# A decoder layer: small sums of routing, biases and norms moved from VectorE to GpSimd, with a new order of the work

## The chip, the cores and the metric

The kernel runs on one core of one Trainium2 chip. The core has five engines, each with an instruction queue of its own that is worked off strictly in order: PE (TensorE, matmuls and transposes into PSUM), DVE (VectorE), ACT (ScalarE), POOL (GpSimd) and SP (SyncE, here for DMAs alone). The engines are tied together by semaphores only. The metric is device microseconds of one execution; lower is better.

## The reference

All tensors are fp32: x is 32 sequences of 64 tokens, 128 wide. Three blocks follow each other, each with a residual and a layer norm:

```python
aiv = x @ W_aiv                                   # 128 -> 3 * 1024
a = sigmoid(a_proj + decay_bias); i = sigmoid(i_proj)
u = sqrt(max(1 - a*a, 1e-8)) * (i * v)
h = scan over the 64 tokens: decays a, inputs u   # with clamps at 1e-10
x = layernorm(x + h @ W_mix + b_mix)

x = layernorm(x + (softmax(q k' / sqrt(8) + mask) v) @ Wp.T + bp)   # 16 heads, keys = values = ctx

logits = x @ routing_W.T + expert_bias            # 8 experts
act = sqrt(softplus(logits)); top 2 of 8; combine = act at the two, else 0
y = silu(x @ sW1 + sb1) @ sW2 + sb2 + sum_e combine_e * (silu(x @ rW1_e + rb1_e) @ rW2_e + rb2_e)
x = layernorm(x + y)
```

## The kernel before, in words

The 2048 tokens are 16 tiles of 128. Four tiles make a group g (0 to 3), the unit of the scan block and of attention. The last block and its norms work on five chunks c: chunks 0 to 2 are whole groups, chunks 3 and 4 are the two halves of the last group.

Scan block, for each group and each of 8 column blocks ct: PE projects a, i and v (`project_a`, `project_i`, `project_v`, L500). ACT makes the gates (`gate_a` L1039, `gate_i` L1048, `gate_square` L1058, `gate_sqrt` L1064). POOL clamps a (`clamp`, L350). DVE makes i times v (`gate_input`, L1555), a running product of a (`decay`, a scan, L1564), the scaled input (`root_input` L1573, `limit` L1582) and the state (`state`, a scan, L1589). PE mixes the states (L519).

Attention, for each group: scores on PE (L551, L557), `score_max` (L1600) and `shift` (L1610) on DVE, the exponential on ACT (L1070), transposes of the probabilities (L569), values (L583), `attend` on DVE (L1623, L1627), the output projection.

Expert block, for each chunk: `hidden` (L635) and silu (L1148); beside it the routing. DVE's `route_logits` adds the bias and finds the two best experts. ACT takes an exponential; DVE's `route_log` makes from it the terms of an exact log(1 + e), with a reciprocal (L1712), and picks the two experts (L1715 to L1718); ACT takes the logarithm; DVE's `route_softplus` puts the softplus together; ACT takes the root; DVE's `route_combine` makes the coefficients and divides each into three bf16 parts. PE turns (`turn_cf`, L642) and spreads them (`spread_cf`, L651), DVE weighs the hidden values with them (`weigh`, L1760), PE multiplies out (`experts_out`, L672), DVE adds the residual (L1674).

Two bias rows, bp and b2, are divided into three bf16 parts, so that bf16 matmuls add them nearly exactly (`split`, eight DVE instructions each, L1527 to L1532).

Each norm: DVE takes statistics (L1636, L1642) and two small sums (`ve`, variance plus epsilon, L1644; `less`, minus the mean, L1645); POOL raises to the power -1/2 (L358) and multiplies (`drop`, L361); ACT applies both (L1114).

Nothing schedules at run time. The order of each engine's calls is written out at the end of its block, and the table BANKS gives the PSUM bank of each product. ACT's order has its table loads as calls of their own (`table`, 57 of them).

## Time and profile before

| | us |
|---|---|
| median of 3 runs | 283.19 (282.25 to 283.36) |
| the profiled execution, whole | 282.77 |
| its span (first to last instruction) | 281.0 |
| DVE busy | 254.6 (91%) |
| PE busy | 250.8 (89%) |
| ACT busy | 232.8 (83%) |
| POOL busy | 59.0 (21%) |

Times in rows are microseconds from the start of the span. A busy share is an average over stages with different limits, so the rows below cut the span where the work changes. Matmuls are pipelined and their ends are modelled, so a busy PE is not a PE at its peak. PEclk is the clock granted to TensorE as a share of 2.4 GHz.

### The profile page before, as it was taken

How to read it: one execution, taken by the hardware profiler on the slowest of the kernel's cores; microseconds unless marked ns; L12 is line 12 of the kernel's file. 1: busy time of each engine (PE TensorE's matmuls, PEld its weight loads, DVE VectorE, ACT ScalarE, POOL GpSimd, SP SyncE). 2: the span in 40 equal slices, each digit the busy share in tenths (PEclk: the TensorE clock that was granted, in tenths of full speed). 3: DMA queues.
4: the chain of work that ended last, by engine and by line, in shares of the span. 5: the costliest groups of instructions: out<-in, count | busy, mean ns of one | idle time of the engine just before them, and what ended most of it. 6: DMA issues, size and time to landing. Idle time of an engine off the chain costs nothing.

```text
span 281.0 us, 4978 instructions
## 1 busy us (share of the span) xinstructions
PE 250.8 (89%) x1509; PEld 136.6 (49%) x1509; DVE 254.6 (91%) x608; ACT 232.8 (83%) x374; POOL 59.0 (21%) x90
## 2 busy tenths in 40 slices
PE   7997889998799899878999899979999899998881
PEld 5443334443233446433554364834457655776661
DVE  7699999999999999999999999999999888867652
ACT  4899979987999989969999998889973487666961
...
GB/s 177 258 264 209 102 2 1 11 13 11 3 5 13 12 14 2 2 0 9 11 2 9 9 5 0 3 11 7 47 12 4 0 41 1 2 0 3 11 45 19
DMA packets 18949, 9.48 MB, mean 34 GB/s; under 512 B 2789, under 2 KB 18924, under 8 KB 18924
## 3 DMA queue, kind: packets, MB, share of 16 engines
...
q8 instruction: 12, 0.20, 0.3%
q14 instruction: 13, 0.11, 0.1%
...
HBM read 7.07 MB, written 1.05 MB: 29 GB/s over the span
## 4 chain that ended last, share of the span: by engine, by line
DVE 37%; PE 31%; issue 17%; ACT 11%; DMA 1%; POOL 1%; DVEq 1%; ACTq 0%; POOLq 0%
DVE h_buf L1589 6%; PE bank L672 6%; PE bank L500 5%; DVE h_buf L1564 5%; DVE q_buf L1582 4%; PE bank L635 4%; DVE iv_buf L1555 4%; DVE q_buf L1573 4%; PE bank L583 3%; PE bank L557 3%; PE bank L519 3%; PE bank L569 2%; DVE prob L1610 2%; DVE smax L1600 2%; ACT prob L1070 1%
## 5 line engine op out<-in xcount | busy, mean ns | idle before, releaser
L500 PE MATMUL bank<-xT,waiv_sb 128*128 128x512 f32 x192 | 92.5, 605 | 3.9 <-ACT xT L1028 2.4
L500 PEld LDWEIGHTS bank<-xT,waiv_sb 128*128 128x128 f32 x192 | 33.8, 190 | 43.5 <-issue 32.1
L350 POOL TENSOR_SCALAR a_buf<-a_buf 128x512 f32<-128x512 f32 x32 | 25.5, 798 | 111.6 <-ACT a_buf L1039 110.7
L1564 DVE TENSOR_TENSOR_SCAN h_buf<-a_buf,restart 128x520 f32<-128x520 f32 x32 | 40.4, 1261 | 2.4 <-POOL a_buf L350 2.4
L1589 DVE TENSOR_TENSOR_SCAN h_buf<-a_buf,q_buf 128x520 f32<-128x520 f32 x32 | 40.4, 1266 | 0.0
L519 PE MATMUL bank<-h_buf,wmix_sb 128*128 128x512 f32 x64 | 33.2, 610 | 3.6 <-DVE h_buf L1589 2.2
L358 POOL TENSOR_TENSOR rstd<-ve,minus_half 128x4 f32<-128x4 f32 (+1 forms) x14 | 14.3, 1018 | 103.4 <-DVE less L1645 103.4
L1114 ACT ACTIVATE r<-r,drop,rstd 128x128 f32<-128x128 f32 x48 | 19.9, 483 | 8.9 <-POOL drop L361 8.8
L635 PE MATMUL bank<-attnT,w_sb 128*128 128x512 f32 (+3 forms) x50 | 22.9, 550 | 3.0 <-issue 1.2
L1039 ACT ACTIVATE a_buf<-bank,vec 128x512 f32<-128x512 f32 x32 | 21.8, 687 | 4.6 <-DVE h_buf L1589 3.7
L583 PEld LDWEIGHTS bank<-v,probT 128*64 128x64 f32 x512 | 17.0, 137 | 14.7 <-issue 11.7
L1077 ACT ACTIVATE probT<-bank 128x512 f32<-128x512 f32 x32 | 18.5, 592 | 5.6 <-PE bank L569 5.4
L1582 DVE SCALAR_TENSOR_TENSOR q_buf<-h_buf,q_buf 128x520 f32<-128x520 f32 x32 | 23.0, 720 | 0.0
L1573 DVE SCALAR_TENSOR_TENSOR q_buf<-q_buf,iv_buf 128x512 f32<-128x512 f32 x32 | 22.4, 700 | 0.0
L1610 DVE TENSOR_TENSOR prob<-bank,smax 128x512 f32<-128x512 f32 x32 | 21.7, 681 | 0.3 <-issue 0.2
L1555 DVE TENSOR_TENSOR iv_buf<-bank,iv_buf 128x512 f32<-128x512 f32 x32 | 21.6, 677 | 0.4 <-PE bank L500 0.4
L1600 DVE TENSOR_REDUCE smax<-bank 128x8 f32<-128x512 f32 x32 | 21.6, 679 | 0.4 <-PE bank L557 0.4
L1048 ACT ACTIVATE iv_buf<-bank 128x512 f32<-128x512 f32 x32 | 18.6, 596 | 3.7 <-PE bank L500 1.7
L569 PE MATMUL bank<-ident,prob 128*128 128x128 f32 x128 | 18.9, 278 | 3.1 <-ACT prob L1070 1.3
L583 PE MATMUL bank<-v,probT 128*64 128x18 f32 x512 | 19.3, 213 | 2.3 <-ACT iv_buf L1048 1.5
L1070 ACT ACTIVATE prob<-prob 128x512 f32<-128x512 f32 x32 | 19.5, 624 | 1.1 <-DVE prob L1610 0.9
L569 PEld LDWEIGHTS bank<-ident,prob 128*128 128x128 f32 x128 | 14.5, 141 | 11.2 <-issue 7.1
...
## 6 DMA issues: line engine op xcount, KB each, us to landing
...
kexp<-cT SPq DMA_DIRECT2D x128, 8.0 KB
...
```

Of the source, the lines that this page charges most:

```text
L500: nc.tensor.matmul(held(what, g * CT + ct)[:, :], waiv_sb[:, part, ct * P:(ct + 1) * P], xT[:, g * TOK:(g + 1) * TOK], start=True, stop=Tr ...
L519: nc.tensor.matmul(held("mix", g)[:, :], wmix_sb[:, ct, :], seqs(h_buf, ct), start=(ct == 0), stop=(ct == CT - 1)).then_inc(mix_done, 1)
L569: last = nc.tensor.transpose(tile(held("probs", U), p), tile(prob[u % PB], p), ident[:, :])
L583: last = nc.tensor.matmul(held("values", T)[b * S:(b + 1) * S, pair * 2 * VC:(pair + 1) * 2 * VC], probT[u % 2][:, p * P + b * S:p * P + ( ...
L635: nc.tensor.matmul(held("hidden", c * (MT + 1) + m)[0:width, 0:CHUNKS[c][1] * P], w1_sb[:, m * P:m * P + width], x2T[:, cols(c)], start=Tr ...
L1555: nc.vector.tensor_tensor(iv_buf[:, n % RING, :], held("zv", n)[:, :], iv_buf[:, n % RING, :], ALU.mult).then_inc(iv_made, 1)
L1564: nc.vector.tensor_tensor_scan(h_buf[:, ct, :], a_buf[:, ct, :], restart[:, :], 0.0, ALU.mult, ALU.add).then_inc(g_made, 1)
L1573: nc.vector.scalar_tensor_tensor(seqs(q_buf, qn), seqs(q_buf, qn), CLAMP, toks(iv_buf[:, qn, :]), ALU.max, ALU.mult).then_inc(sig_made, 1)
L1582: nc.vector.scalar_tensor_tensor(q_buf[:, qn, :], h_buf[:, ct, :], 1.0, q_buf[:, qn, :], ALU.min, ALU.mult).then_inc(u_made, 1)
L1589: nc.vector.tensor_tensor_scan(h_buf[:, ct, :], a_buf[:, ct, :], q_buf[:, n % RING, :], 0.0, ALU.mult, ALU.add).then_inc(h_made, 1)
L1600: nc.vector.tensor_reduce(smax[:, u, :], s3(held("scores", U)[:, :]), AXX, ALU.max).then_inc(max_made, 1)
L1610: nc.vector.tensor_tensor(s3(prob[u % PB][:, :]), s3(held("scores", U)[:, :]), smax[:, u, :].unsqueeze(2).to_broadcast([P, HH, S]), ALU.su ...
```

## The change

On POOL now, with instructions that its engine has: the two divisions of bias rows (`split` and `gather`, in six pieces each among the clamps); the norms' two small sums (in `inverse_root`); and for chunks 0 to 2 the routing's `route_pick`, `route_log`, `route_softplus` and `route_combine`. The reciprocal of the routing stays on DVE, as a call of its own (`route_inverse`). Chunks 3 and 4 keep their routing on DVE. A call on POOL names in `behind` what it must come after. The bank table and the written order of PE, ACT, DVE and POOL are new throughout; ACT has 47 table loads instead of 57. The stores have a semaphore each, and next logits wait for the earlier chunk's coefficients.

```diff
@@ gpsimd
             def inverse_root(n, i, first, wide, before):
+                pool.wait_ge(mv_made[n], first + wide)
+                nc.gpsimd.tensor_scalar(ve[n][:, at], mv[n][:, at, 1], EPS, None, ALU.add).then_inc(dev_made[n], 1)
+                nc.gpsimd.tensor_scalar(less[n][:, at], mv[n][:, at, 0], -1.0, None, ALU.mult).then_inc(dev_made[n], 1)
                 pool.wait_ge(dev_made[n], 2 * i + 1)
                 nc.gpsimd.tensor_tensor(rstd[n][:, at], ve[n][:, at], minus_half[:, at], ALU.pow).then_inc(root_made[n], 1)
...
+            def split(rows, to, name, done, first, last):
...
+                for n in range(first, last):
+                    step(nc.gpsimd.tensor_copy(b2_part[n][:, :], rows[:, :]))
+                    if n < PART - 1:
+                        step(nc.gpsimd.tensor_tensor(rows[:, :], rows[:, :], b2_part[n][:, :], ALU.subtract))
+            def gather(to, name, done, n):
...
+                step(nc.gpsimd.tensor_scalar(b2_part[n][:, :], b2_part[n][:, :], part_of[:, n:n + 1], None, ALU.mult))
+                if n:
+                    step(nc.gpsimd.tensor_tensor(b2_part[0][:, :], b2_part[0][:, :], b2_part[n][:, :], ALU.add))
+                if n == PART - 1:
+                    step(nc.gpsimd.tensor_copy(to[:, :], b2_part[0][:, :]))
...
+            def route_pick(c, behind):
+                pool.wait_ge(topf_made, c + 1)
+                pool.wait_ge(*behind)
+                nc.gpsimd.tensor_tensor(rt[10][:, sl, :], iota_f[:, sl, :], pick(0), ALU.subtract).then_inc(pick_step, 1)
...
+            def route_log(c, behind):
+                pool.wait_ge(expl_made, c + 1)
+                pool.wait_ge(*behind)
+                nc.gpsimd.tensor_scalar(u[:, sl, :], e[:, sl, :], 1.0, None, ALU.add).then_inc(route_step, 1)
+                step(1)
...
+            def route_softplus(c, behind):
...
+            def route_combine(c, behind):
...
             clamp(3, 1)
+            route_pick(0, behind=(a_clamped, 26))
+            values2(2, behind=(picked, 1))
+            split_b2(5, behind=(v2_made, 6))
+            route_log(0, behind=(b2_step, 11))
+            route_softplus(0, behind=(route_step, 4))
+            route_combine(0, behind=(sp_made, 1))
             clamp(3, 2)
@@ vector
-                nc.vector.tensor_scalar(ve[n][:, at], mv[n][:, at, 1], EPS, None, ALU.add).then_inc(dev_made[n], 1)
-                nc.vector.tensor_scalar(less[n][:, at], mv[n][:, at, 0], -1.0, None, ALU.mult).then_inc(dev_made[n], 1)
...
+            def route_inverse(c):
+                dve.wait_ge(route_step, c * ROUTE + 4)
+                nc.vector.reciprocal(rc[:, sl, :], dg[:, sl, :]).then_inc(route_step, 1)
```

On DVE, in the second half of the scan of group 2, the routing of chunk 0 stood between two scans (`rt` are its small tiles, `h_buf` the scans). Before:

```order
L1582 SCALAR_TENSOR_TENSOR q_buf<-h_buf,q_buf 128x520
L1564 SCALAR_TENSOR_TENSOR h_buf<-a_buf,restart 128x520
L1705 TENSOR_SCALAR rt2<-rt1 128x32
L1707 TENSOR_SCALAR rt4<-rt2 128x32
L1708 TENSOR_SCALAR rt11<-rt2 128x32
L1710 TENSOR_SCALAR rt5<-rt4 128x32
L1712 RECIPROCAL rt6<-rt5 128x32
L1715 TENSOR_TENSOR rt10<-iota_f,top_f 128x32
L1716 TENSOR_TENSOR rt7<-iota_f,top_f 128x32
L1718 TENSOR_TENSOR rt10<-rt10,rt7 128x32
L1589 SCALAR_TENSOR_TENSOR h_buf<-a_buf,q_buf 128x520
```

The same place of DVE now, where the reciprocal stands alone:

```order
L1720 TENSOR_TENSOR prob0<-bank2,smax 128x512
L1674 SCALAR_TENSOR_TENSOR h_buf<-a_buf,restart 128x520
L1692 SCALAR_TENSOR_TENSOR q_buf<-h_buf,q_buf 128x520
L1665 TENSOR_TENSOR iv_buf<-bank7,iv_buf 128x512
L1699 SCALAR_TENSOR_TENSOR h_buf<-a_buf,q_buf 128x520
L1836 RECIPROCAL rt6<-rt5 128x32
L1692 SCALAR_TENSOR_TENSOR q_buf<-h_buf,q_buf 128x520
```

Seven of the eight small instructions left DVE here; the reciprocal now waits for POOL's `rt5`.

On POOL, at the same time of the work, there stood clamps (`a_buf`), a norm (`rstd`, `drop`) and the masked values (`v`). Before:

```order
L350 TENSOR_SCALAR a_buf<-a_buf 128x8x64 x3
L358 TENSOR_TENSOR rstd1<-ve1,minus_half 128x4
L361 TENSOR_TENSOR drop1<-less1,rstd1 128x4
L350 TENSOR_SCALAR a_buf<-a_buf 128x8x64 x2
L381 TENSOR_TENSOR v20<-ctx_key,mask_key 64x64x8 x2
```

POOL now, between the second and the third clamp of the last group (the end of this run of instructions, `route_softplus` and `route_combine`, is not shown):

```order
L355 TENSOR_SCALAR a_buf<-a_buf 128x8x64 x2
L423 TENSOR_TENSOR rt10<-iota_f,top_f 128x32
L424 TENSOR_TENSOR rt7<-iota_f,top_f 128x32
L426 TENSOR_TENSOR rt10<-rt10,rt7 128x32
L428 TENSOR_SCALAR rt10<-rt10 128x32
L502 TENSOR_TENSOR v20<-ctx_key,mask_key 64x64x8 x2
L394 TENSOR_SCALAR b2_part2<-b2_part2,part_of 81x128
L396 TENSOR_TENSOR b2_part0<-b2_part0,b2_part2 81x128
L398 COPY b2_bf<-b2_part0 81x128
L437 TENSOR_SCALAR rt2<-rt1 128x32
L439 TENSOR_SCALAR rt4<-rt2 128x32
```

Thirteen POOL instructions now lie between the end of DVE's `route_logits(0)` and `rt5`: the eleven shown behind the clamps' row (the values, L502, count twice) and two more of `route_log`.

## Rows read from the trace of the kernel before

**Rows 1.** The page, busy time by engine with shares of the span.
```profile
PE 250.8 (89%) x1509; PEld 136.6 (49%) x1509; DVE 254.6 (91%) x608; ACT 232.8 (83%) x374; POOL 59.0 (21%) x90
```
**Rows 2.** The page, the chain that ended last, shares of the span by engine.
```profile
DVE 37%; PE 31%; issue 17%; ACT 11%; DMA 1%; POOL 1%; DVEq 1%; ACTq 0%; POOLq 0%
```
**Rows 3.** Two stretches: length, then busy us of each engine (instructions), PEclk, DMA.
```profile
9.90:218.90 209.00, 191.78 (x1073) 95.58 (x1072) 205.84 (x404) 186.18 (x285) 40.74 (x49) 1.00 0.15 32
218.90:281.00 62.10, 50.98 (x413) 35.92 (x411) 43.03 (x190) 41.24 (x82) 10.51 (x18) 0.93 0.05 14
```
**Rows 4.** Stretches of DVE: constants, division of bp, division of b2.
```profile
19.29:20.19 0.90, 0.90 (x4) 0.43 (x3) 0.87 (x5) 0.90 (x3) 0.82 (x2) 1.00 1.19 202
20.19:23.39 3.20, 3.07 (x12) 1.41 (x10) 2.92 (x9) 3.17 (x8) 1.05 (x2) 1.00 1.20 197
110.37:113.49 3.12, 3.12 (x39) 2.05 (x38) 2.84 (x10) 3.11 (x6) 1.24 (x2) 1.00 0.00 0
```
**Rows 5.** Sums of four stretches each: moved routing of chunk 0, of chunk 1.
```profile
sum 3.20, PE 3.09 PEld 1.27 DVE 2.86 ACT 3.17 POOL 0.34; mean PE 0.77 PEld 0.32 DVE 0.71 ACT 0.79 POOL 0.09
sum 2.96, PE 2.96 PEld 1.95 DVE 2.62 ACT 2.42 POOL 0.00; mean PE 0.74 PEld 0.49 DVE 0.65 ACT 0.61 POOL 0.00
```
**Rows 6.** Timeline of DVE: start, length; a norm's first small sum, the next work.
```profile
218.85 0.17 DVE L1644 TENSOR_SCALAR ve<-mv 128x4 f32<-128x4 f32 x1
219.00 0.25 DVE L1623 RECIPROCAL rden<-bank 128x16 f32<-128x16 f32 x1
```
**Rows 7.** Timeline of DVE: scans and an instruction beside POOL.
```profile
54.69 1.64 DVE L1564 TENSOR_TENSOR_SCAN h_buf<-a_buf,restart 128x520 f32<-128x520 f32 x1
...
152.37 1.23 DVE L1564 TENSOR_TENSOR_SCAN h_buf<-a_buf,restart 128x520 f32<-128x520 f32 x1
153.52 1.22 DVE L1589 TENSOR_TENSOR_SCAN h_buf<-a_buf,q_buf 128x520 f32<-128x520 f32 x1
...
165.56 1.23 DVE L1589 TENSOR_TENSOR_SCAN h_buf<-a_buf,q_buf 128x520 f32<-128x520 f32 x1
...
185.88 0.69 DVE L1582 SCALAR_TENSOR_TENSOR q_buf<-h_buf,q_buf 128x520 f32<-128x520 f32 x1
```
**Rows 8.** Timeline of POOL: clamps and a norm's two steps, beside DVE or alone.
```profile
55.61 1.13 POOL L350 TENSOR_SCALAR a_buf<-a_buf 128x512 f32<-128x512 f32 x1 [0.37 <-ACT a_buf L1039]
...
165.72 1.87 POOL L358 TENSOR_TENSOR rstd<-ve,minus_half 128x4 f32<-128x4 f32 x1 [6.83 <-DVE less L1645]
168.00 0.61 POOL L350 TENSOR_SCALAR a_buf<-a_buf 128x512 f32<-128x512 f32 x1
...
185.47 1.02 POOL L358 TENSOR_TENSOR rstd<-ve,minus_half 128x4 f32<-128x4 f32 x1 [0.98 <-DVE less L1645]
186.57 0.20 POOL L361 TENSOR_TENSOR drop<-less,rstd 128x4 f32<-128x4 f32 x1
```
**Rows 9.** Groups of DVE by form: count, busy us and mean ns, idle before.
```profile
L1589 DVE TENSOR_TENSOR_SCAN h_buf<-a_buf,q_buf 128x520 f32<-128x520 f32 x32 | 40.4, 1266 | 0.0
L1564 DVE TENSOR_TENSOR_SCAN h_buf<-a_buf,restart 128x520 f32<-128x520 f32 x32 | 40.4, 1261 | 2.4 <-POOL a_buf L350 2.4
L1582 DVE SCALAR_TENSOR_TENSOR q_buf<-h_buf,q_buf 128x520 f32<-128x520 f32 x32 | 23.0, 720 | 0.0
```
**Rows 10.** Groups of POOL by form: count, busy us and mean ns, idle before.
```profile
L350 POOL TENSOR_SCALAR a_buf<-a_buf 128x512 f32<-128x512 f32 x32 | 25.5, 798 | 111.6 <-ACT a_buf L1039 110.7 <-POOL v L389 0.2
L358 POOL TENSOR_TENSOR rstd<-ve,minus_half 128x4 f32<-128x4 f32 x10 | 11.4, 1142 | 79.8 <-DVE less L1645 79.8
L381 POOL TENSOR_TENSOR v<-ctx_key,mask_key 64x512 f32<-64x512 f32 x8 | 8.3, 1038 | 0.9 <-POOL a_buf L350 0.2
L361 POOL TENSOR_TENSOR drop<-less,rstd 128x4 f32<-128x4 f32 x10 | 3.0, 304 | 0.8
```
**Rows 11.** Groups of ACT: one table load.
```profile
L1161 ACT ACT_TABLE_LOAD x1 | 1.3, 1283 | 0.0
```
**Rows 12.** A stretch near the end: busy us as in Rows 3, PEclk 0.50.
```profile
272.00:275.40 3.40, 3.22 (x16) 2.92 (x14) 0.16 (x2) 0.18 (x1) 0.00 (x0) 0.50 0.14 39
```

More of the change, by code:

```diff
@@ L308, in _ @@
             store(4)
-            sp.wait_ge(out_done, 16 * len(CHUNKS))
+            for done in out_done:
+                sp.wait_ge(done, 16)
         @block.gpsimd
@@ new lines, in _ @@
+            hidden(0, 4, after=(shifted, 11))
+            scores(1, 3, after=(silu_made, 2), second=(shifted, 12))
+            project_v(3, 0, after=(silu_made, 4))
+            mix(2, 0, after=(shifted, 13))
+            turn_probs(1, 1, after=(lg_made, 1))
+            values(1, 0, after=(iv_made, 25))
+            turn_probs(1, 2, after=(silu_made, 5))
+            mix(2, 1)
+            prep(12, after=(prob_copied, 10))
+            values(1, 1)
+            turn_probs(1, 3, after=(prob_copied, 11))
@@ new lines, in _ @@
+            mix(2, 2)
+            project_a(3, 2, after=(prep_copied, 13))
+            project_i(3, 1, after=(attn_made, 5))
+            project_i(3, 2, after=(shifted, 14))
+            project_a(3, 3, after=(prob_copied, 9))
+            mix(2, 3)
+            mix(2, 4)
+            turn_cf(0, after=(shifted, 15))
+            values(1, 2, after=(prob_copied, 12))
+            values(1, 3)
+            experts_out(0, 0, after=(a_made, 27))
+            spread_cf(0, 0, after=(shifted, 16))
@@ new lines, in _ @@
+            hidden(1, 3, after=(silu_made, 7))
+            turn_probs(2, 2, after=(prob_copied, 17))
+            mix(3, 1)
+            mix(3, 2)
+            scores(2, 2, after=(silu_made, 9), second=(silu_made, 8))
+            project_v(3, 7, after=(shifted, 20))
+            values(2, 0, after=(shifted, 17))
+            hidden(1, 4, after=(iv_made, 31))
+            values(2, 1)
+            mix(3, 3)
+            scores(2, 3, after=(shifted, 21), second=(prob_copied, 19))
+            turn_cf(1, after=(prob_copied, 18))
@@ L941, in _ @@
[L941 to L942 removed]
             values(3, 2, after=(prob_copied, 26))
[L944 to L945 removed]
+            hidden(2, 0, after=(shifted, 29))
             values(3, 3)
[L947 to L950 removed]
@@ L951, in _ @@
-            spread_cf(2, 0, after=(cfT_made, 3))
-            spread_cf(2, 1, after=(attn_made, 14))
-            spread_cf(2, 2, after=(shifted, 30))
+            scores(3, 3, after=(attn_made, 13), second=(prob_copied, 27))
+            hidden(2, 1, after=(attn_made, 14))
+            hidden(2, 2, after=(lg_made, 3))
+            hidden(2, 3, after=(shifted, 30))
+            turn_cf(2, after=(shifted, 31))
+            hidden(2, 4, after=(shifted, 27))
+            spread_cf(2, 0, after=(silu_made, 12))
@@ new lines, in _ @@
+            gate_i(2, 1)
+            gate_i(2, 2)
+            gate_a(2, 3)
+            table("natural_log_exp_and_others")
+            exps(0, 5)
+            probs_copied(0, 4)
+            exps(0, 6)
+            gate_square(2, 1)
+            probs_copied(0, 5)
+            exps(0, 7)
+            table("sigmoid_and_others")
+            gate_a(2, 4)
+            probs_copied(0, 6)
+            gate_square(2, 2)
+            gate_square(2, 3)
+            probs_copied(0, 7)
+            gate_i(2, 3)
@@ new lines, in _ @@
+            exps(1, 4)
+            probs_copied(1, 2)
+            gate_square(3, 0)
+            prep_copy(12)
+            table("sqrt_and_others")
+            route_sqrt(0)
+            gate_sqrt(2, 5)
+            gate_sqrt(2, 6)
+            gate_sqrt(2, 7)
+            table("sigmoid_and_others")
+            gate_i(3, 1)
+            probs_copied(1, 3)
+            gate_i(3, 2)
+            gate_a(3, 2)
+            combine_copied(0)
+            gate_a(3, 3)
+            gate_square(3, 1)
@@ L1900, in _ @@
             score_max(1, 4)
+            shift(1, 3)
+            score_max(1, 5)
+            shift(1, 4)
+            decay(2, 5)
+            limit(2, 2)
+            gate_input(3, 0)
+            state(2, 2)
+            route_inverse(0)
+            limit(2, 3)
+            score_max(1, 6)
+            shift(1, 5)
+            score_max(1, 7)
+            limit(2, 4)
+            attend(1, 0)
+            state(2, 3)
             root_input(2, 5)
-            score_max(1, 5)
-            limit(2, 4)
```

1404 lines of the change are left out of this document (692 added, 712 removed).

## The prediction, made before the changed kernel had run

> **What bounds the kernel now.** I read the page's busy line first: DVE is busy 91% of the span, PE 89%, ACT 83%, POOL 21% [rows 1]. Three engines near 90% could each be the bound, so the next view is the chain that ended last: DVE has 37% of it, PE 31%, ACT 11% [rows 2]. The chain mixes two parts, so I cut the span where residual1(3), the last group's first residual, is done. From the first scan at 9.90 to 218.90 DVE works 205.84 of 209.00 us, 98.5%, while PE has 191.78 and ACT 186.18. In the 62.10 us behind it DVE works only 43.03, PE 50.98, ACT 41.24 [rows 3]. So the first stretch is DVE's queue: what leaves DVE there shortens the span, as long as nobody else is late. The second is a chain of hand-overs, in which DVE's time is worth nothing by itself but its place in the chain is.
>
> **The change part by part.**
>
> *Work that leaves DVE in the first stretch.* I count from the first moved instruction to the start of the next piece of work, since a dependent small instruction holds the queue longer than it is busy. Division of bp 3.20, of b2 3.12 [rows 4]. Routing of chunk 0: 3.20 in four pieces, chunk 1: 2.96 [rows 5]; each is 16 instructions, without the reciprocal that stays. Two small sums of a norm: 0.15 from 218.85 to 219.00 [rows 6], seven norms in the stretch, 1.05. Three constant preparations, 0.90 [rows 4], move to the head, where DVE idles 2.4 us for the first clamp [rows 9], so they cost nothing there; if that idle time were gone, they would cost the 0.90 again. Sum: 3.20 + 3.12 + 3.20 + 2.96 + 1.05 + 0.90 = 14.4 us.
>
> *Can PE and ACT follow?* 209.0 - 14.4 is 194.6 us. PE's 191.78 would be 98.5% of that, but PE's busy time counts modelled ends, so I take it as a bound that is not reached. ACT's 186.18 falls by table loads: ahead of normalise1(3) the old order has 49 of its 57, the new 38 of its 47. 11 x 1.28 us [rows 11] is 14.1, so ACT needs 172.
>
> *What POOL's new work costs DVE.* POOL and DVE disturb each other. The clamp of 55.61 took 1.13 us against 0.61 alone, and the scan at 54.69 took 1.64 against 1.23 [rows 7, 8]; the clamps' mean is 0.798 [rows 10]. On the two scan lines DVE lost (1.266 - 1.23 + 1.261 - 1.23) x 32 = 2.1 us against the quiet scan's 1.23, and on L1582 (0.720 - 0.69) x 32 = 1.0 [rows 7, 9]: 3.1 us for 25.5 us of clamps, 0.12 per us. The trace before has no routing sums and no division on POOL. A 128-wide piece lies between the 0.20 of a 4-wide product [rows 8] and a quarter of a 512-wide one, 0.26 [rows 10], with two inputs; I take 0.3 each with the wait for its forerunner. In the stretch that is 22 pieces of division, 36 of routing and 14 of norms, 72 x 0.2 to 0.3, up to 22 us: x 0.12 is 2.6 us. The low end: the 0.20 product at 186.57 ran just behind an instruction of 0.69 that was not lengthened [rows 7, 8], so the small ones cost nothing, and the 22 divisions alone cost 6.6 x 0.12 = 0.8. I take 2.0, nearer the clamps.
>
> The Trainium skill, "SBUF — State Buffer", section "Who interferes with whom", says why: a VectorE instruction with two SBUF inputs and a GpSimd instruction that reads SBUF exclude each other for a whole instruction. By that rule alone each new POOL step could wait out a 1.23 us scan. The rows agree that it happens (1.87 below) and that it is not the rule (1.02 below).
>
> *Waits that the change adds on DVE.* Behind route_inverse(0) the whole scan of group 2 is queued. From the end of route_logits(0) DVE has three scans and seven instructions of 0.6 until then: scans follow at 1.15 [rows 7], so 3 x 1.15 + 7 x 0.6 = 7.65 us. POOL has 13 instructions for the same: two values at 1.04 [rows 10] and 11 at 0.3, 5.4 us, plus waits for DVE. Their size: of ten 4-wide powers the mean is 1.142 against 1.02 alone, of ten products 0.304 against 0.20 [rows 8, 10], about 0.11 each; clamps wait 0.19. At 0.19, POOL needs 7.9 us, so DVE waits 0.2; at 0.43 it would need 11.0, and DVE waits 3.3. Behind weigh(0,0) there are 11.75 us of DVE for ten POOL steps (5 of softplus, 5 of combine, 3.0 to 7.3 us with waits of 0 to 0.43) and about 3.5 us of ACT and PE; it holds. For chunk 1 DVE has 10.65 us and POOL only the four steps of route_log. The division of bp stands between clamps 4 and 8, which the scans wait for: 11 x 0.3 = 3.3 us of POOL's queue, hidden while clamps wait for ACT (110.7 us of idle time [rows 10]), else up to 3. Sum 0 to 6.3; I take 2.5, as the low end supposes that ACT's exponential and root come on time.
>
> *The tail.* Chunk 2's routing was 16 steps of DVE, about 3.0 us as chunk 1's, and becomes 18 of POOL, 5.4: +2.4 on the way to turn_cf(2), behind which PE has other work queued (50.98 of 62.10 busy [rows 3]); I take 1.0. A norm now has two POOL steps of 0.20 ahead of the power in place of 0.15 on DVE, +0.25, on the chain in about four norms: 1.0. ACT has one table load more there (9 in place of 8), 1.28, hidden by its 20.9 us of idle time. And TensorE ran the last products at PEclk 0.50, 1.2 GHz, for 3.40 us [rows 12]; at 2.4 GHz the 3.22 us would be 1.6. Another order may lose or win such stretches. Bounds -2 to +5, taken +2.0.
>
> *Sum:* -14.4 + 2.0 + 2.5 + 2.0 = -7.9. The profiled execution took 282.77 us, so 274.9; the runs' median 283.19 lies 0.4 above it, so I forecast **275.2 us**. All low ends: -14.4 + 0.8 + 0 - 2 = -15.6, 267.6 at the median. All high ends: -14.4 + 2.6 + 6.3 + 5 = -0.5, 282.7.
>
> **The rivals.**
>
> *A. The shared access turns the gift round (slower).* If every new POOL step waits as the power at 165.72 did (1.87 against 1.02, 0.85 more, behind the scan of 165.56 [rows 7, 8]), the 13 steps to rt5 take 5.4 + 11.1 = 16.5 us against 7.65: DVE waits 9. Weighing: 10 x 1.15 + 3.5 = 15.0 against 11.75, 3.3 more, and the same for chunk 1, 3.3. The 22 divisions hold clamps back by 22 x 0.85 = 19 us, of which I let a third through, 6. That is 21.6 in place of 2.5: 294. At a wait of 0.43 the same sum is 3.3 + 0 + 0 + 3 = 6.3, 279. It passes 283.2 where a step waits about 0.55 on average; at 0.6 it gives 285. For it: the 64 scans alone are 64 x 1.15 = 74 of the stretch's 209 us [rows 7, 9]. Against it: the means, 0.11 to 0.19. The Trainium skill, "Perfetto Trace Analysis", section "Optimizing Scalar/DVE Operations", warns that moving work between VectorE and GpSimd might not help, since they share a read port. By that rule rivals A and B would be likelier than I make them.
>
> *B. Another bound takes over (no change, or little).* PE's 191.78 us or the dependences of the new order stop the stretch near 205: -4, and with the tail's +2.0 to +4 the time is 281 to 283.2; I price it at 282. For it: PE's 91.8% in the stretch. Against it: PEclk is 1.00 there and the chain gives DVE more than PE.
>
> *C. The whole gift arrives.* Waits hidden and no loss in the tail: -14.4 + 0.8, 269.6. For it: 14.1 us less of ACT.
>
> That the change does not do what it says can be ruled out: DVE's written order comes to 392 entries in place of 478.
>
> **How the numbers follow.** Forecast 0.63, A 0.10, B 0.13, C 0.14. About 0.5%, 1.4 us, is what a measurement can tell from no change: 281.8 to 284.6. Faster: forecast 0.62, C 0.14, half of B 0.06: 0.82. Same: half of B 0.07 and a little of the forecast and of A: 0.09. Slower: the rest of A, 0.09. The range 268.0 to 282.5 takes in the forecast, C and half of B, and nearly all the bounds.
>
> **What would show it.** Right: from the first scan to residual1(3) about 199 us in place of 209 (14.4 less, 2.0 and 2.5 more), with DVE still busy 97% or more; small POOL steps of 0.2 to 0.5 us; route_inverse(0) waiting under 2 us; ACT with about 47 loads. Wrong: DVE idle for POOL's rt5 or for clamps over 5 us in all (A), PE busy all through while DVE idles (B), or a tail longer than 66 us.

## The result and the profile after

Before: 283.27 us, median of 4 runs (282.25 to 284.32). After: 280.06 us, median of 4 (279.55 to 281.18); ratio 0.9892 [0.9845, 0.9939], so 1.1% faster. The forecast was 275.2 us, 8 below; 3.2 came. The same kernel run again beside later experiments gave 280.23 us and 0.9871 [0.9819, 0.9924]. The profiled execution took 281.18 us (before 282.77), its span is 279.1 us.

The page's busy line, which answers to [rows 1]:

```profile
PE 252.6 (91%) x1505; PEld 136.1 (49%) x1505; DVE 241.5 (87%) x516; ACT 220.8 (79%) x364; POOL 112.5 (40%) x194
```

The chain that ended last, as in [rows 2]:

```profile
PE 40%; DVE 30%; issue 15%; POOL 6%; ACT 6%; DMA 2%; DVEq 0%; POOLq 0%; ACTq 0%
```

And the two stretches of [rows 3], cut at the same places of the program (the first scan; the end of the last group's first residual with its statistics):

```profile
11.20:213.30 202.10, 192.79 (x1076) 95.84 (x1074) 196.23 (x340) 172.67 (x275) 87.67 (x122) 1.00 0.15 30
213.30:279.10 65.80, 52.38 (x419) 36.39 (x417) 38.42 (x159) 42.93 (x83) 17.05 (x50) 0.90 0.05 14
```

DVE lost 13.1 us of work on the page, and POOL took on 53.5, four times that. The first stretch fell by 6.9 us (209.00 to 202.10), not by the 9.9 of the forecast; the second grew by 3.7 (62.10 to 65.80), not by 2.0; and the first scan starts 1.3 later. In the first stretch DVE is still the engine that sets the time, 97.1% busy, but it now idles 5.9 us in place of 3.2. In the second profile of the same kernel the first scan starts at 10.34, the span is 277.6, the stretch is the same to 0.05 us; so most of the 1.3 is chance of one execution.

Four lines hold the scans and the two instructions between them, 128 of DVE's instructions. Columns as in [rows 9]:

```profile
L1699 DVE TENSOR_TENSOR_SCAN h_buf<-a_buf,q_buf 128x520 f32<-128x520 f32 x32 | 41.9, 1308 | 0.0
L1674 DVE TENSOR_TENSOR_SCAN h_buf<-a_buf,restart 128x520 f32<-128x520 f32 x32 | 41.1, 1284 | 2.7 <-POOL a_buf L355 2.7
L1692 DVE SCALAR_TENSOR_TENSOR q_buf<-h_buf,q_buf 128x520 f32<-128x520 f32 x32 | 23.8, 745 | 0.0
L1683 DVE SCALAR_TENSOR_TENSOR q_buf<-q_buf,iv_buf 128x512 f32<-128x512 f32 x32 | 23.8, 744 | 0.0
L1720 DVE TENSOR_TENSOR prob<-bank,smax 128x512 f32<-128x512 f32 x32 | 21.7, 680 | 0.1
L1710 DVE TENSOR_REDUCE smax<-bank 128x8 f32<-128x512 f32 x32 | 21.6, 678 | 3.6 <-PE bank L702 3.4
L1836 DVE RECIPROCAL rt<-rt 128x32 f32<-128x32 f32 x3 | 1.0, 346 | 0.8 <-POOL rt L442 0.8
```

Of the kernel before, the lines that [rows 9] doesn't have (the second of the two instructions between the scans, and the two that read a bank):

```profile
L1573 DVE SCALAR_TENSOR_TENSOR q_buf<-q_buf,iv_buf 128x512 f32<-128x512 f32 x32 | 22.4, 700 | 0.0
L1610 DVE TENSOR_TENSOR prob<-bank,smax 128x512 f32<-128x512 f32 x32 | 21.7, 681 | 0.3 <-issue 0.2
L1600 DVE TENSOR_REDUCE smax<-bank 128x8 f32<-128x512 f32 x32 | 21.6, 679 | 0.4 <-PE bank L557 0.4
```

Against 1266, 1261 and 720 in [rows 9], and 700 for root_input before (L1573), the first four are (42 + 23 + 25 + 44) ns x 32 = 4.3 us longer (4.1 in the second profile). The two lines that read a bank (L1720, L1710) are not: 680 and 678 ns against 681 and 679. So what costs DVE time is POOL beside an instruction whose inputs both lie in SBUF. This is what the Trainium skill says, "SBUF — State Buffer", section "Who interferes with whom": a VectorE instruction with at most one SBUF input, outside its two-port modes, does not contend with GpSimd, one with two contends with a GpSimd instruction that reads SBUF. Here the trace agrees: the four lines are longer, the two are not.

### The profile page after: what moved, and what is told of

The parts are those of the page before. It is cut to its first block, busy times and chain, and to the rows that moved or that the text cites. A ratio compares the mean times of both kernels' runs of the same rounds, so it can differ in the third digit from the quotient of the medians.

```text
span 279.1 us, 5010 instructions
## 1 busy us (share of the span) xinstructions
PE 252.6 (91%) x1505; PEld 136.1 (49%) x1505; DVE 241.5 (87%) x516; ACT 220.8 (79%) x364; POOL 112.5 (40%) x194
## 4 chain that ended last, share of the span: by engine, by line
PE 40%; DVE 30%; issue 15%; POOL 6%; ACT 6%; DMA 2%; DVEq 0%; POOLq 0%; ACTq 0%
PE bank L645 10%; DVE h_buf L1699 5%; PE bank L817 5%; PE bank L664 5%; PE bank L728 4%; DVE q_buf L1692 4%; DVE h_buf L1674 4%; DVE q_buf L1683 4%; PE bank L780 3%; PE bank L702 3%; DVE iv_buf L1665 3%; PE bank L714 3%; ACT r L1258 2%; DVE smax L1710 2%; DVE prob L1720 2%
## 5 line engine op out<-in xcount | busy, mean ns | idle before, releaser
L645 PE MATMUL bank<-xT,waiv_sb 128*128 128x512 f32 x192 | 94.8, 613 | 1.6 <-DVE iv_buf L1665 1.2
L355 POOL TENSOR_SCALAR a_buf<-a_buf 128x512 f32<-128x512 f32 x32 | 29.5, 923 | 70.2 <-ACT a_buf L1183 68.6
L1674 DVE TENSOR_TENSOR_SCAN h_buf<-a_buf,restart 128x520 f32<-128x520 f32 x32 | 41.1, 1284 | 2.7 <-POOL a_buf L355 2.7
L1699 DVE TENSOR_TENSOR_SCAN h_buf<-a_buf,q_buf 128x520 f32<-128x520 f32 x32 | 41.9, 1308 | 0.0
L363 POOL TENSOR_SCALAR ve<-mv 128x4 f32<-128x4 f32 (+1 forms) x14 | 5.4, 388 | 60.9 <-DVE mv L1752 60.6
L1710 DVE TENSOR_REDUCE smax<-bank 128x8 f32<-128x512 f32 x32 | 21.6, 678 | 3.6 <-PE bank L702 3.4
L1692 DVE SCALAR_TENSOR_TENSOR q_buf<-h_buf,q_buf 128x520 f32<-128x520 f32 x32 | 23.8, 745 | 0.0
L1683 DVE SCALAR_TENSOR_TENSOR q_buf<-q_buf,iv_buf 128x512 f32<-128x512 f32 x32 | 23.8, 744 | 0.0
L780 PE MATMUL bank<-attnT,w_sb 128*128 128x512 f32 (+3 forms) x50 | 22.0, 556 | 1.3 <-ACT hs L1292 1.3
L1720 DVE TENSOR_TENSOR prob<-bank,smax 128x512 f32<-128x512 f32 x32 | 21.7, 680 | 0.1
L1202 ACT ACTIVATE q_buf<-a_buf 128x512 f32<-128x512 f32 x32 | 20.0, 627 | 0.0
L714 PE MATMUL bank<-ident,prob 128*128 128x128 f32 x128 | 19.6, 278 | 0.2 <-ACT prob L1214 0.2
```

Source lines behind the costliest of these rows:

```text
L355: nc.gpsimd.tensor_scalar(seqs(a_buf, ct), seqs(a_buf, ct), 1.0, TINY, ALU.min, ALU.max).then_inc(a_clamped, 1)
L645: nc.tensor.matmul(held(what, g * CT + ct)[:, :], waiv_sb[:, part, ct * P:(ct + 1) * P], xT[:, g * TOK:(g + 1) * TOK], start=True, stop=Tr ...
L714: last = nc.tensor.transpose(tile(held("probs", U), p), tile(prob[u % PB], p), ident[:, :])
L780: nc.tensor.matmul(held("hidden", c * (MT + 1) + m)[0:width, 0:CHUNKS[c][1] * P], w1_sb[:, m * P:m * P + width], x2T[:, cols(c)], start=Tr ...
L1674: nc.vector.tensor_tensor_scan(h_buf[:, ct, :], a_buf[:, ct, :], restart[:, :], 0.0, ALU.mult, ALU.add).then_inc(g_made, 1)
L1683: nc.vector.scalar_tensor_tensor(seqs(q_buf, qn), seqs(q_buf, qn), CLAMP, toks(iv_buf[:, qn, :]), ALU.max, ALU.mult).then_inc(sig_made, 1)
```

## The experiments

Every kernel ran beside the kernel before on the same chip; ratios are to it. By "stretch" and "tail" I mean, from here on, first scan to the start of residual1(3), and from there to the end. The kernel before, and the changed kernel in its second profile, which the variants are compared with (columns as in [rows 3]):

```profile
9.90:216.95 207.05, 189.82 (x1053) 93.65 (x1051) 203.96 (x395) 186.18 (x285) 40.74 (x49) 1.00 0.15 32
216.95:281.00 64.05, 52.93 (x439) 37.84 (x435) 44.91 (x200) 41.24 (x82) 10.51 (x18) 0.93 0.05 13
```

```profile
10.30:210.50 200.20, 190.92 (x1037) 94.11 (x1036) 194.35 (x332) 171.97 (x274) 87.57 (x122) 1.00 0.15 31
210.50:277.60 67.10, 54.48 (x454) 38.26 (x453) 40.20 (x168) 43.48 (x84) 16.97 (x50) 0.92 0.05 14
```

**Again.** No edit.

> The changed kernel once more and nothing else, beside the others of this set, so that they are compared on one chip. Every theory: 279.5 to 281.5 us, 1.0 to 1.3% below the kernel before. It also tells what of its head is chance: in its profile the first scan started at 11.25 us, in those of four variants at 10.0 to 10.6. If it starts below 10.7 here, the 1.3 us of the head were that one execution's.

280.23 us (278.28 to 280.65). The first scan starts at 10.34 us: 0.9 of the 1.3 us in the head was that execution's.

**The head.** The kernel before runs 12 transposes with unused results ahead of its first projections, the changed one 4.

```diff
+            warm_up(0, 1)
+            warm_up(4, 4)
             prep(0)
-            warm_up(0, 2)
+            warm_up(5, 2)
```

> The changed kernel with two groups of four transposes put back ahead of its first transposes of x, as the kernel before had them. Theory (the gain was lost piece by piece, 1.3 us of it in the head: without these transposes the first projections take 1.06 to 1.22 us in place of 0.59): the first projections fall to about 0.6 us, the first scan starts at 9.9 to 10.2 us in place of 11.25, and the whole is 1.0 to 1.3 us shorter than the changed kernel, 278.8 to 279.1. Rival (the scans' lateness comes from the order of projections or from DVE's constants moved ahead): first scan stays past 11 us and the time within 0.3 of the changed kernel.

279.49 us, 0.9855 [0.9803, 0.9907]: 0.7 us below the changed kernel, within the intervals. The first scan starts at 10.17, but the first projection still took 1.22 us, and the variants without these transposes started the scan anywhere from 10.0 to 11.3. My theory is not borne out: the scan came as early as it said, but not by shorter projections, and what the head takes varies with the execution.

**One part back on DVE at a time**, the rest as changed.

```diff
-            split_bp(0, behind=(a_clamped, 4))        # and 11 more pieces on POOL
+                split(bp_rows, bp_bf, "bp", bp_step)  # DVE, behind the key mask; b2 behind residual1(1)
```

> The changed kernel with the bf16 division of both biases back on DVE (16 instructions, 6.3 us in the kernel before), the rest as changed. Theory (a moved piece is worth its DVE time less what it costs beside the scans; the 22 POOL steps of the division lengthened DVE's instructions by about 1.75 us): 6.3 less 1.75 and less up to 1 us of clamps that come earlier, so 3.5 to 4.6 us slower than the changed kernel, about 284. Rival (POOL's steps cost DVE through the shared access as much as they take off it): within 1 us of the changed kernel, or faster.

281.06 us, 0.9898 [0.9848, 0.9948]. The stretch is 201.95 us, 1.75 longer, not 3.5 to 4.6: DVE works 4.3 us more there (198.68) and idles 2.6 less; its waits at score_max and at route_inverse(0) are gone. More than half of what the division's move freed on DVE had become idle time. The rival's number holds, but not its reason: what took the gift was waiting, not the shared access.

```diff
-            route_pick(0, behind=(a_clamped, 26))     # POOL: pick, log, softplus, combine of chunks 0 to 2
-            route_inverse(0)                          # DVE
+            route_log(0)                              # DVE, then softplus and combine a few instructions on
```

> The changed kernel with the routing sums of chunks 0 to 2 back on DVE (6.4 us of DVE time ahead of residual1(3)), the rest as changed. Theory (the routing steps on POOL lengthened DVE's instructions by only about 0.2 us, so their move was worth nearly its whole DVE time, less about 0.6 us in which route_inverse(0) waits): the stretch to residual1(3) grows by 5 to 6 us; in the tail DVE has room, so 4.5 to 6.5 us slower than the changed kernel, 284.5 to 286.5. Rival (the longer chain over POOL is what took the gain back): the time is the changed kernel's or below, 278 to 281.

286.35 us, 1.0085 [1.0051, 1.0120]: 6 slower. The stretch is 205.3 (5.1 more), the tail 68.75. The theory holds in the stretch, where the move was worth most of its DVE time (5.1 of 6.4 us); 1.65 us of the 6 came in the tail, where it had seen none.

```diff
-                nc.gpsimd.tensor_scalar(ve[n][:, at], mv[n][:, at, 1], EPS, None, ALU.add)      # inverse_root
+                nc.vector.tensor_scalar(ve[n][:, at], mv[n][:, at, 1], EPS, None, ALU.add)      # stats; less too
...
```

> The changed kernel with the two small sums of each norm back on DVE (14 norms, 0.15 us each), the rest as changed. Theory (on POOL these sums stand on a chain and wait out DVE's long instructions: 1.00 and 0.57 us at 108 us, 1.27 and 0.56 at 114.6, in place of 0.23; the first scores of group 1, for which DVE waits 1.75 us, hang on them): DVE's work grows by 1.9 us, of which 1.1 ahead of residual1(3), but 2 to 3 us of its waits there go and each of four norms of the tail loses 0.3: 277 to 279 us, 1 to 3 below the changed kernel. Rival (DVE is the bound, so what is put back on it costs its time): 281 to 282.

280.51 us, 0.9878 [0.9811, 0.9946]: no difference. The chain is as the theory has it. POOL in the changed kernel, the norm of group 1 and that of chunk 0 (start, length):

```profile
108.00 1.00 POOL L363 TENSOR_SCALAR ve<-mv 128x4 f32<-128x4 f32 x1 [0.17 <-DVE mv L1752]
109.08 0.57 POOL L364 TENSOR_SCALAR less<-mv 128x4 f32<-128x4 f32 x1
109.61 1.04 POOL L366 TENSOR_TENSOR rstd<-ve,minus_half 128x4 f32<-128x4 f32 x1
...
114.63 1.27 POOL L363 TENSOR_SCALAR ve<-mv 128x4 f32<-128x4 f32 x1
115.97 0.56 POOL L364 TENSOR_SCALAR less<-mv 128x4 f32<-128x4 f32 x1
116.51 1.03 POOL L366 TENSOR_TENSOR rstd<-ve,minus_half 128x4 f32<-128x4 f32 x1
```

and what DVE did meanwhile and waited for after:

```profile
107.76 1.21 DVE L1699 TENSOR_TENSOR_SCAN h_buf<-a_buf,q_buf 128x520 f32<-128x520 f32 x1
108.88 0.67 DVE L1692 SCALAR_TENSOR_TENSOR q_buf<-h_buf,q_buf 128x520 f32<-128x520 f32 x1
...
114.64 1.23 DVE L1674 TENSOR_TENSOR_SCAN h_buf<-a_buf,restart 128x520 f32<-128x520 f32 x1
...
121.90 0.69 DVE L1710 TENSOR_REDUCE smax<-bank 128x8 f32<-128x512 f32 x1 [1.75 <-PE bank L702]
```

A sum of 4 numbers per partition ends as the scan beside it does: 1.00 at 109.0, 1.27 at 115.9. On POOL the two sums took 1.6 to 1.9 us where DVE had needed 0.15 [rows 6]. With them back on DVE its waits at score_max in the stretch fell from 2.4 to 0.8 us, but 1.4 us of work came back, and POOL's steps moved against the scans so that the four lines became 2.0 us longer still (means 1304, 1315, 768, 752). Gain and loss cancel: the stretch is 201.60, 1.4 longer, the tail 1.0 shorter.

**Move and order apart.** The change is a move and a new order. Each was run without the other: the move in the order and banks of before (calls on POOL put where DVE had them), and the new order with everything back on DVE (calls put where POOL's results were needed). These places were chosen by the times of the profiles and not searched.

```diff
-            route_softplus(0)                                  # DVE's order of before
+            route_softplus(0, behind=(a_clamped, 29))          # POOL, between clamp(3, 4) and clamp(3, 5)
...
```

> The order and banks of the kernel before, with the whole move: division, routing sums of chunks 0 to 2 and the norms' sums on POOL, placed there at the times at which DVE had them. Theory (the move gives 15.8 us less of DVE, new POOL steps take back about 2 in contention and 2 to 4 in waits; what else was lost, the old products beside scans and the late routing of the tail, came with the new order): 274 to 277 us, below the changed kernel. Rival (the move alone gives less, because PE's and ACT's order then end last; only the new order lets it work): 280 or above.

> The order and banks of the changed kernel with everything back on DVE: division, routing and norms' sums. Theory (the gain is the move's): slower than the kernel before by 1 to 2%, 286 to 289 us, the sum of what routing (5.4 us) and division (about 1) cost when put back alone, less what the norms' sums give. Rival (the new order made the gain and the move gave nothing): 279 to 281, as the changed kernel.

| | order of before | new order |
|---|---|---|
| work on DVE | 284.37 us | 295.09 us, 1.0384 [1.0323, 1.0446] |
| work on POOL | 287.88 us, 1.0158 [1.0098, 1.0218] | 280.23 us, 0.9871 [0.9819, 0.9924] |

The first theory falls, and so does the second's rival; the second theory has the direction, not the size (295 us for 286 to 289). Alone each half is slower than the kernel before; together they are faster. Stretch and tail, first of the move in the old order, then of the new order with the work on DVE (columns as in [rows 3]):

```profile
10.20:219.90 209.70, 190.88 (x1053) 94.47 (x1052) 194.63 (x331) 186.36 (x285) 84.66 (x119) 0.99 0.15 30
219.90:283.60 63.70, 51.76 (x439) 36.71 (x435) 40.01 (x168) 41.29 (x82) 18.94 (x52) 0.95 0.05 14
```

```profile
11.30:225.20 213.90, 194.31 (x1037) 94.24 (x1036) 208.08 (x392) 171.46 (x274) 51.06 (x51) 0.98 0.14 28
225.20:293.30 68.10, 54.81 (x454) 38.21 (x452) 44.51 (x200) 43.75 (x84) 8.36 (x16) 0.92 0.05 14
```

In the old order the move takes 9.3 us off DVE (203.96 to 194.63 busy), and DVE idles 15.1 us where it idled 3.1: the stretch is 2.7 longer. DVE's waits there, over the whole span (in all, times, longest):

```profile
DVE rden L1744 <- PE bank L728: 6.6, 4, 3.3
DVE ctx_nat L1889 <- PE bank L796: 6.5, 4, 2.9
...
DVE h_buf L1685 <- POOL a_buf L355: 3.5, 2, 1.9
DVE q_buf L1694 <- ACT q_buf L1209: 2.5, 2, 2.2
DVE smax L1721 <- PE bank L702: 2.5, 5, 0.9
```

```profile
PE 48%; ACT 22%; DVE 14%; issue 12%; POOL 3%; ACTq 0%; DVEq 0%; POOLq 0%
```

The chain has only 14% of DVE: PE and ACT end last, as I read it because their order was written for a DVE that is busy until then. At 21.4 us, for example, DVE waits 2.2 us behind a table load of ACT that the old order could afford while DVE was at the constants and the division. In the new order with the work on DVE, DVE is 97.3% busy in the stretch, and there the move shortens the stretch by 213.90 - 200.20 = 13.7 us.

Two more things are read here. The four lines are 6.1 us longer than before in the new order with nothing moved:

```profile
L1672 DVE TENSOR_TENSOR_SCAN h_buf<-a_buf,restart 128x520 f32<-128x520 f32 x32 | 42.0, 1314 | 2.7 <-POOL a_buf L355 2.7
L1697 DVE TENSOR_TENSOR_SCAN h_buf<-a_buf,q_buf 128x520 f32<-128x520 f32 x32 | 42.0, 1313 | 0.0
L1690 DVE SCALAR_TENSOR_TENSOR q_buf<-h_buf,q_buf 128x520 f32<-128x520 f32 x32 | 24.7, 773 | 0.0
L1681 DVE SCALAR_TENSOR_TENSOR q_buf<-q_buf,iv_buf 128x512 f32<-128x512 f32 x32 | 23.6, 738 | 0.0
```

They are 2.9 us longer in the old order with everything moved (1268, 1255, 737, 779). And the tail is 68.1 us in the new order with nothing moved and 63.7 in the old with everything: its loss belongs to the order.

**Old products beside scans.** In the changed kernel POOL's two products of group 0 (L502) run from 50.07 for 2.73 us. DVE then, and in the variant:

```diff
-            values2(0, behind=(a_clamped, 13))
...
+            values2(0, behind=(a_clamped, 15))
+            values2(1, behind=(v2_made, 2))
```

```profile
49.41 1.04 DVE L1692 SCALAR_TENSOR_TENSOR q_buf<-h_buf,q_buf 128x520 f32<-128x520 f32 x1
50.37 1.52 DVE L1683 SCALAR_TENSOR_TENSOR q_buf<-q_buf,iv_buf 128x512 f32<-128x512 f32 x1
51.82 2.08 DVE L1699 TENSOR_TENSOR_SCAN h_buf<-a_buf,q_buf 128x520 f32<-128x520 f32 x1
```

```profile
48.17 1.03 DVE L1692 SCALAR_TENSOR_TENSOR q_buf<-h_buf,q_buf 128x520 f32<-128x520 f32 x1
49.13 0.68 DVE L1683 SCALAR_TENSOR_TENSOR q_buf<-q_buf,iv_buf 128x512 f32<-128x512 f32 x1
49.73 1.23 DVE L1699 TENSOR_TENSOR_SCAN h_buf<-a_buf,q_buf 128x520 f32<-128x520 f32 x1
```

> The changed kernel with one old piece of POOL work, the two 64x512 products of group 0, moved from 50 us (beside a limit, a root_input and a scan that took 1.04, 1.52 and 2.08 us) to 70 us (beside score_max and shift, which were not lengthened there). Theory (what contention took beyond the forecast comes from where the order puts the old 512-wide POOL work, not from the new small steps): those three fall back to 0.7, 0.7 and 1.2 us, the two scan lines and L1683, L1692 together lose about 2 us, and the whole is 1 to 2 us shorter than the changed kernel, 278 to 279. Rival (the new steps make the contention): the same loss turns up elsewhere and the time stays within 0.3 of it.

The 1.52 and 2.08 us fell to 0.68 and 1.23, the first (beside a clamp) stayed; the stretch is 198.8 us, 1.4 shorter. But the median is 280.43 us (275.68 to 283.21), no better: TensorE's mean granted clock lay between 0.952 and 0.986 from run to run, and the time went with it, 283.2 us at 0.952 and 275.7 at 0.986. At the same clock the variant is shorter: 278.24 us against 280.0 to 281.2 of the changed kernel's runs at 0.975, and 275.68 against 278.28 at 0.986.

And with 10 of the division's 12 pieces left out on POOL, the last of each bias a plain copy:

```diff
-            split_bp(0, behind=(a_clamped, 4))
-            split_bp(1, behind=(bp_step, 2))
...
```

> The changed kernel without the bf16 division: each bias is rounded once, in one POOL step, in place of 12 (the 3 parts are left out of the computation, and the two bias terms in the output with them). It tells what 22 moved POOL steps cost where DVE has nothing of them. Theory (they lengthen DVE's instructions by 1.75 us and hold up clamps and one chain by 1 to 2): 1.5 to 3.5 us shorter than the changed kernel, 277 to 279. Rival (division on POOL is free, since DVE waits elsewhere for PE and ACT in the same stretch): within 0.5 of it, 280; with it goes that divide_dve, at 281, lost little more by having the division on DVE.

279.37 us, 0.9849 [0.9798, 0.9900], 0.6 to 0.9 below the changed kernel, within the intervals. The stretch is 198.65 us, 1.55 shorter, of which only 0.25 is DVE's work. Without the 20 steps the four lines are as long as with them, 4.0 us over before:

```profile
L1689 DVE TENSOR_TENSOR_SCAN h_buf<-a_buf,q_buf 128x520 f32<-128x520 f32 x32 | 41.6, 1301 | 0.0
L1664 DVE TENSOR_TENSOR_SCAN h_buf<-a_buf,restart 128x520 f32<-128x520 f32 x32 | 41.1, 1284 | 2.0 <-POOL a_buf L355 2.0
L1673 DVE SCALAR_TENSOR_TENSOR q_buf<-q_buf,iv_buf 128x512 f32<-128x512 f32 x32 | 24.0, 751 | 0.0
L1682 DVE SCALAR_TENSOR_TENSOR q_buf<-h_buf,q_buf 128x520 f32<-128x520 f32 x32 | 23.6, 737 | 0.0
```

What lay beside them can be counted in the traces. Each of the 128 instructions falls into a column by what POOL did during it; beside the count stands what these instructions took over the mean of those of their kind that had nothing beside them.

| | a 512-wide clamp or product | small steps alone | nothing |
|---|---|---|---|
| before | 24, 4.0 us | 8, 0.0 us | 96 |
| changed (second profile) | 37, 7.2 us | 39, 1.6 us | 52 |
| changed, division left out | 39, 8.4 us | 24, 0.1 us | 65 |
| new order, work on DVE | 39, 10.4 us | 6, 0.0 us | 83 |
| move in the order of before | 30, 6.3 us | 39, 1.2 us | 59 |

So the small steps do lengthen the scans, by 1.6 us in the changed kernel. The larger part of the rise, 3.2 us, is old 512-wide work that meets more of them in the new order (the products of `values2` alone went from 0.1 to 2.6 us). With the division left out its 1.5 us were gone, and the products met other scans for as much.

**The tail.** Granted clock from 255 to 267 us, the changed kernel and the kernel before (PEclk is the third number from the end):

```profile
255.00:267.00 12.00, 8.98 (x34) 6.32 (x35) 6.79 (x39) 9.48 (x16) 0.00 (x0) 0.64 0.00 0
```

```profile
255.00:267.00 12.00, 11.07 (x59) 8.53 (x60) 8.68 (x52) 10.79 (x22) 0.94 (x2) 0.86 0.04 10
```

In the changed kernel PE is busy 4.5 of the 8 us from 250 to 258, and from 260 to 265 its granted clock is 0.50, the lower level, 1.2 GHz. (In the second profile it is 0.57 from 255 to 267.) Five groups of four transposes in PE's gaps:

```diff
             hidden(3, 2, after=(attnT_made, 5))
+            warm_up(11, 5)                 # and behind hidden(3,4), turn_x2(4), logits(4), hidden(4,1)
```

> The changed kernel with five groups of four transposes (results unused) put between TensorE's steps from hidden(3,2) to hidden(4,1), where it waits. Theory (the granted clock of 0.50 from 255 to 267 us costs the tail 2 to 3 us): the clock stays at 1.00 there, the products of chunk 3 take half as long, 277.5 to 279. Rival 1 (TensorE waits for ACT and DVE there, so its clock is worth little): within 0.5 of the changed kernel. Rival 2 (the transposes stand in the way): slower by up to 3.

277.83 us (277.30 to 278.07), 0.9783 [0.9738, 0.9828]: 2.4 us below the changed kernel. The tail is 64.85, 2.25 shorter, though the clock is 0.86 from 255 to 267 and not the expected 1.00.

```profile
255.00:267.00 12.00, 10.20 (x63) 7.93 (x61) 7.70 (x44) 10.44 (x19) 0.00 (x0) 0.86 0.00 0
```

The Trainium skill, "TensorE: Matmul & The Clock Gate", section "Loop structure matters more than you think", says that a kernel's loop nest decides whether TensorE's matmuls stay warm, and gives a long wait between matmuls as the bad case. The rows agree: two orders of the same products have 0.64 and 0.86. Is it a loss of the new order, or to be had before as well?

```diff
             logits(3, after=(x2T_made, 4))
+            warm_up(11, 0)                 # twice; twice behind turn_cf(4), once behind spread_cf(4, 0)
```

> The kernel before with five groups of transposes in its tail's gaps (two behind logits(3), two behind turn_cf(4), one behind spread_cf(4,0)), where its clock falls to 0.50 from 255 to 258 us and to 0.6 to 0.8 from 270 to 276. Theory (the lost clock costs the new order about 2.4 us and the old one 1 or less, because the old order keeps TensorE busy from 250 to 270): within 1.2 us of the kernel before. Rival (the clock takes as much from either order, and has no part in the missing gain): 2 us or more below the kernel before.

283.20 us, 0.9974 [0.9945, 1.0003]: 0.7 us, at the edge of what the interval tells from nothing. The old order has without these transposes the 0.86 that the new one reaches with them. In the variant's profile (an execution of 285.63 us, among the longer of its twelve) the low clock only moved: it is 1.00 from 255 to 258 and from 270 to 276, where it had been 0.50 and 0.72, and 0.61 from 262 to 267, where it had been 1.00. The two shortest, 281.2 and 281.3 us at a mean clock of 0.992, have no profile. So the transposes win 2.4 us in the new order and 0.7 in the old; whether other places would win more in the old one was not tried. What in the new order costs the clock? I moved chunk 3's logarithm and root ahead of its silu:

```diff
-            table("silu_and_others")
-            silu(3, 0)
...
+            route_ln(3)
+            table("sqrt_and_others")
+            route_sqrt(3)
...
```

> The changed kernel with another order for chunk 3's routing in the tail: its logarithm and root on ACT ahead of silu(3,*) (one table load less), its log and combine on DVE ahead of route_logits(4), turn_cf(3) on PE ahead of turn_x2(4). Nothing goes back to DVE. Theory (the tail's 67.1 us in place of 64.1 come from the new order, which puts chunk 3's root at 258.7 us behind silu(3,*): DVE waits 3.5 us for it, PE is busy 4.5 of 8 us from 250 to 258 and then has a granted clock of 0.50 to 0.54 until 267): from residual1(3) to the end 64 to 65.5 us, DVE's wait for softplus(3) under 1 us, the whole 277 to 278.5. Rival (the tail is longer because chunk 2's routing and the norms' sums run on POOL): the tail stays at 66.5 to 67.5 and the time at 280.

280.65 us, 0.9890 [0.9843, 0.9936]: nothing. The wait for softplus(3) is gone, and route_logits(4) waits 6.3 us in its place, because PE stands 5.8 us in front of hidden(3,4), for a bank that silu(3,1) sets free (and turn_x2(4) needs that of silu(3,3)); PE is busy 0.23 of the 3 us from 255 on. With the later products added it is the same, 280.76 us, 0.9869 [0.9803, 0.9935], though at a clock of 0.976 it took 278.93 us where tail_order took 280.75 to 281.24 at 0.975 and 0.976.

> The changed kernel with both: the order of tail_order and the later products of values_late. Theory (both losses came with the new order and add): 276 to 277.5, the fastest of all, 2.5 to 4 below the changed kernel. Rival (what values_late won is given back by waits, what tail_order won by TensorE's clock): 279 to 280.5.

**Together.**

> The changed kernel with the five groups of transposes of tail_warm, and with the two products of group 0 at 70 us in place of 50, as in values_late. Theory (DVE's instructions that lie beside a 512-wide POOL product are longer, and ahead of residual1(3) this is time): about 1.4 us less DVE work there and 1.0 to 1.7 us less in all than tail_warm, 276.2 to 277, ratio to the kernel before 0.973 to 0.975 against 0.978. Rival (what DVE wins, it waits for PE and ACT): as tail_warm, 277.5 to 278.

277.64 us (275.08 to 281.16), 0.9803 [0.9757, 0.9849]: unsettled. Its profile caught the longest execution: the clock falls in the stretch, at 150 to 155 us, and DVE waits 2.9 us for values; the four lines are 1.8 us shorter than tail_warm's. At a clock of 0.992 it took 276.91 us against 277.55 to 278.07 of tail_warm, at 0.995 275.08 against 277.86.

So at the same clock the later products make each of the three kernels 0.6 to 3 us shorter, but in 13 of the 18 runs with them the mean clock is below the lowest of the kernel that they were added to (0.975 for the changed kernel and for tail_order, 0.990 for tail_warm). What lowers it, but for the one profile above, is not shown.

> The changed kernel with seven groups of transposes in the tail (two more ahead of logits(4)), the products of group 0 at 70 us, and the norms' two small sums back on DVE. Theory (the sums on POOL lie on chains on which they wait out DVE's instructions; with the products out of the way, taking them back gives more than the 1.9 us of DVE that they cost): 0.5 to 2 us below warm_values, 275 to 276. Rival (DVE's time ahead of residual1(3) is the bound, 1.1 us is lost there and the chains have slack): 0.5 to 1.5 us above it.

276.95 us (275.65 to 277.03), 0.9777 [0.9746, 0.9809], the fastest median and 2.2% below the kernel before. The stretch is 199.45 us. Against tail_warm that is 0.9 us, within the intervals, so whether the norms' sums back on DVE helped is not shown. Its clock was 0.992 to 0.996 in all six runs, with the products late.

```diff
             x1_copied(3)
+            normalise3(1)
             normalise2(2)
...
             silu(2, 4)
-            normalise3(1)
```

> warm_all with one call moved on ACT: normalise3(1) at about 217 us, where ACT waits 2.8 us for the norm of chunk 2, in place of 236 us behind silu(2,*). Its store then lands 20 us earlier. Theory (in the changed kernel's chain residual3(2) waits 2.8 us for that store, with residual2(3) and the last chunks' logits queued behind it on DVE): DVE's wait for the store goes, residual3(2) starts 1 to 1.5 us earlier, held by the last product of chunk 2, and the whole is 0.7 to 1.5 us below warm_all, 275.4 to 276.3. Rival (values and transposes of the last group set the end, and residual3(2) has slack): within 0.4 us of warm_all.

277.08 us, 0.9770 [0.9716, 0.9823]: the rival holds. residual3(2) waits 2.5 us, as in warm_all; both profiles put that wait down to the last product of chunk 2.

## Why the prediction was right in direction and wrong in size

It forecast -7.9 us; the medians gave -3.2 and -4.1, the second profile's span -3.4 (281.0 to 277.6). The terms, and the same with the rows of that profile:

| term | taken | measured | from |
|---|---|---|---|
| work that leaves DVE | -14.4 | -13.7 | DVE busy in the stretch 203.96 to 194.35, less the next line |
| POOL beside DVE's instructions | +2.0 | +4.1 | the four lines' means |
| DVE's waits in the stretch | +2.5 | +2.8 | idle 3.1 to 5.85 |
| first scan later | 0 | +0.4 | 9.91 to 10.34 |
| tail | +2.0 | +3.05 | 64.05 to 67.10 |
| sum | -7.9 | -3.4 | |

- *The step that failed* is "What POOL's new work costs DVE", 2.0 us taken and 4.1 measured, the largest part (2.1) of the 4.5 us between forecast and result. It priced the new steps alone, and held the old clamps and products to be where they were. By the counts the new steps cost 1.6 us, and the old 512-wide work, which the sum put at nothing more, costs 3.2 more than before: 37 of the 128 instructions lie beside it, not 24. (The counts rise by 4.7 in all, the means by 4.1, as the undisturbed instructions were some ns shorter.) That this is the order's doing shows in the new order with nothing moved (6.1 us). The range of this term (0.8 to 2.6) left it out. That the new steps came near 2.0 is luck: the 70 in the stretch took 41 us on POOL, not up to 22, and cost DVE 0.04 us for each of these, not 0.12.
- *The tail* was taken at +2.0 for chunk 2's routing and the norms on POOL. The size was near, the reason wrong: the move costs the tail nothing in the old order (63.70 against 64.05), and the new order costs 4 us with nothing moved. The prediction had named the clock as a risk. The transposes of tail_warm take 2.25 us off the tail, but such transposes take 0.7 off the old order as well, so about 1.5 of the 3.05 us can be put down to the clock.
- *The waits* look right in size, and are not. Idle time grew by 2.8 us, but the moved instructions had also stood for 1.2 us of idle time between them ([rows 4], [rows 5]: queue time less DVE's busy time), which the 14.4 us counted. Waits for other engines in the stretch went from 0.6 to 4.9 us, 4.3 more. route_inverse waits 0.7 to 0.8, as forecast under 2; the largest is score_max, 1.75 us behind the norms' sums. Those were priced as POOL steps of 0.2 to 0.3 in the stretch and took 1.0 to 1.27 beside a scan.
- *Work that leaves DVE* was right, but became time only in the new order. In the old the same move made the stretch 2.7 us longer. The prediction counted ACT's 11 fewer loads (the traces bear them out: 50 and 39 up to the start of residual1(3)) only to see that ACT can follow; whether they or another part of the new order let the gain through, no run separates.
- *Rivals.* A (shared access) is real at single places, the two norms above, and not enough on average. The 70 new steps took 0.58 us each, the 28 of them beside no scan or limit or root_input 0.29, so they were 0.29 longer for it, half of the 0.55 that would have made the kernel slower. (By A's own sum the turn is at 0.58, and 0.6 gives 284 us, not 285.) B (another bound) is half right: with the division back on DVE only 1.75 of its 4.3 us showed as time, so 2.6 of the gift had gone into idle time. C, the whole gift, falls.

By its own marks: DVE 97% busy, route_inverse under 2 us and ACT's 47 loads are met, and the tail by the cut of [rows 3], 65.80, stayed just under 66; 199 us in the first stretch became 202.1, and of the 70 small POOL steps 34 took over 0.5 us. Left open is what the tail lost beside the clock, about 1.5 us, and what lowers the clock where the products come later.
